# A macaron block on eight cores: ScalarE takes over the second layer norm, and the fourth group's third layer is made token by token

## The chip, the cores and the metric

The kernel runs on all 8 cores of one Trainium2 chip, the same program on each. No core talks to another. A core handles one half of one batch entry's queries: 512 tokens of its own and the 512 tokens of the other half, which it needs as keys and values. The time is device microseconds of the slowest core; the runs shown are of one kernel, 3 of them for the kernel before.

## The reference

`x` is (4, 1024, 128) float32. Three residual steps follow each other, each on a layer norm without weights (mean and variance over the 128 features, eps 1e-5):

```
def ffn(x):                                  # k0 256x512, k1 512x512, k2 512x128: booleans as +1 / -1
    h = s0 * (concat([x, -x]) @ sign(k0))
    h = 2 * relu(h)
    h = s1 * (h @ sign(k1))
    h = 2 * relu(h)
    return s2 * (h @ sign(k2))

def attn(x):
    q, k, v = x @ Wq.T + bq, x @ Wk.T + bk, x @ Wv.T + bv
    qk = q @ k.T                             # per batch entry, 1024 x 1024, no scaling
    theta = 0.5 + 0.2 * sigmoid(qk) + 0.15 * tanh(qk) + 0.1 * relu(qk)
    return (softmax(theta) @ v) @ Wo.T + bo

x = x + 0.5 * ffn(layernorm(x))
x = x + attn(layernorm(x))                   # the "second layer norm"
x = x + 0.5 * ffn(layernorm(x))
```

## The kernel before, in words

**Tiling.** The 1024 tokens of a batch entry are four groups of 256 tokens (two tiles of 128). Groups 0 and 1 are the core's own tokens, 2 and 3 the other half's. The first feed-forward net runs over all four groups. The last one runs over the core's own tokens alone, as groups 4 and 5. The attention scores are made for two key halves h and four query tiles j, each a 128 x 512 block (keys on the columns), so there are eight blocks.

**Precision.** Each operand that goes through TensorE is split into a high and a low part (`HI`, `LO`), both in the one-pass float32r format. ScalarE writes the high part out of PSUM (`h1_high`, `h2_high`, `x_high`, `key_high`, `query_high`), and VectorE the low part as the difference (`h1_low` and so on). TensorE multiplies both parts with the weights and adds them in PSUM.

**A group's first net.** `transpose_pair`, `layer_0` (8 matmuls of 128x256), `layer_1` (32), `layer_2` (8), each in steps that may be mixed with other groups' steps. `layer_2` has the weights as the stationary operand, so its result lies with the features on the partitions: `ffn_out` (ScalarE, L409) copies it out, `transpose_ffn` (two matmuls) turns it, and `residual` (VectorE, two instructions, L633) scales it and adds it to `x_sb`. `layer_2_by_token` has the tokens as the stationary operand instead. Its result is already token by token, and `residual_tile` (L640) adds it straight from PSUM. Before, only group 5 is made that way (16 matmuls of 128x128).

**A group's second layer norm.** `statistics` and `aggregate` (VectorE, two instructions each), `reciprocal_std` (GpSimd: an add and a power), and `normalise` (VectorE, two instructions, L656) give `xn`. `transpose_keys` turns it on TensorE, `key_high`, `key_low` and `key_full` write it out. `queries` folds Wq and Wk into one matrix, `values` uses Wv and Wo folded into one.

**A score block.** `scores` makes three matmuls of 128x512. From its bank `relu_max` (VectorE), `tanh_half` and `tanh_full` (ScalarE) read; `add_full` and `shift_add` (VectorE) put the terms together; `transpose_theta` (four transposes), `exps` (ScalarE) and `attend_both` (8 matmuls per block) follow. `attention_out_both` makes the new `x_sb`.

**Order.** Every engine runs a list written out by hand, in order, with semaphore waits. `nth(ORDER, key)` gives the count that a semaphore must reach, and a wait is left out where an earlier one already covers it. The eight PSUM banks are given out by the tables at L68 to L85. What the change touches: the order tables (L21 to L65), the banks, and the lists of VectorE, ScalarE, TensorE, GpSimd and one wait of SyncE ahead of the second output DMA (L294). Each step of `layer_1` needs the high or the low part of one hidden tile, so the lists decide which engine is waited for.

Of the kernel before, what the change touches and what calls it, by code (L numbers as in the profile page):

```python
# [13 lines left out]
P = 128  # L14
# [8 lines left out]
LAYER_0 = [(0, 0), (0, 1), (1, 1), (1, 0), (2, 1), (2, 0), (3, 1), (3, 0), (4, 0), (4, 1), (5, 1), (5, 0)]  # L23
LAYER_1 = [(0, 0), (0, 1), (1, 1), (1, 0), (2, 0), (2, 1), (3, 1), (3, 0), (4, 1), (4, 0), (5, 1), (5, 0)]
LAYER_2 = [0, 1, 2, 3, 4]
FFN_TRANSPOSES = [0, 1, 2, 3, 4]
KEY_TRANSPOSES = [0, 1, 2, 3]
QUERIES = [0, 1]
SCORES = [(0, 0), (0, 1), (0, 2), (0, 3), (1, 1), (1, 0), (1, 3), (1, 2)]
VALUES = [(1, 1), (1, 0), (2, 1), (0, 1), (2, 0), (0, 0), (3, 0), (3, 1)]  # L30
THETA_TRANSPOSES = [(0, 1), (0, 0), (1, 0), (1, 1), (0, 2), (1, 2), (0, 3), (1, 3)]
ATTENDS_BOTH = [0, 1, 2, 3]
X_TILE_TRANSPOSES = [(4, 0), (4, 1), (5, 0), (5, 1)]
LAYER_2_BY_TOKEN = [(5, 0), (5, 1)]
# [9 lines left out]
TANH_FULL = [(0, 0), (0, 1), (0, 2), (1, 0), (1, 1), (0, 3), (1, 2), (1, 3)]  # L44
VALUE_OUT = [1, 2, 0, 3]
EXPS = [(0, 1), (0, 0), (1, 0), (1, 1), (0, 2), (1, 2), (0, 3), (1, 3)]
STATISTICS = [(1, 0), (0, 0), (2, 0), (3, 0), (0, 1), (1, 1), (2, 1), (3, 1), (5, 2), (4, 2)]
X_LOW = [0, 1, 2, 3, 4, 5]
FIRST_DVE = [1]
MIDDLE_DVE = [0, 1, 2, 3]  # L50
H1_LOW = [(0, 0), (0, 1), (1, 1), (1, 0), (2, 1), (2, 0), (3, 1), (3, 0), (4, 0), (4, 1), (5, 1), (5, 0)]
AGGREGATES = [(1, 0), (3, 0), (0, 0), (2, 0), (0, 1), (1, 1), (2, 1), (3, 1), (4, 2), (5, 2)]
H2_LOW = [(0, 0), (0, 1), (1, 0), (1, 1), (2, 0), (2, 1), (3, 1), (3, 0), (4, 0), (4, 1), (5, 1), (5, 0)]
RESIDUALS = [0, 1, 2, 3, 4]
NORMALISED_DVE = [0, 1, 2, 3]
KEY_LOW = [0, 1, 2, 3]
QUERY_LOW = [0, 1]
RELU_MAX = [(0, 0), (0, 1), (0, 2), (1, 1), (1, 0), (1, 2), (0, 3), (1, 3)]
SHIFT_ADD = [(0, 1), (0, 0), (1, 0), (1, 1), (0, 2), (1, 2), (0, 3), (1, 3)]
THETA = [(0, 0), (0, 1), (0, 2), (1, 0), (1, 1), (1, 2), (0, 3), (1, 3)]  # L60
RECIPROCALS = [0, 1, 2, 3]
X2 = [0, 1, 2, 3]
RESIDUAL_TILES = [(5, 0), (5, 1)]
TOKEN_FACTORS = [1, 0, 2, 3, 4, 5]
# [28 lines left out]
def macaron_kernel(nc, x, w, b, bo, k0, k1, k2, s, out):  # L93
# [19 lines left out]
    with ExitStack() as ctx:  # L113
# [38 lines left out]
        xn = sb("xn", [P, 2 * NJ, D])  # L152

# [74 lines left out]
        normalised_dve = sem("normalised_dve")  # L228
# [53 lines left out]
        def _(sp):  # L282
# [11 lines left out]
            sp.wait_ge(residual_tile_done, 2)  # L294
# [4 lines left out]
        def _(pool):  # L299
# [79 lines left out]
        def _(act):  # L379
# [80 lines left out]
            act.wait_ge(z2_ps, nth(LAYER_1, 0, 1))  # L460
            h2_high(0, 1)
            act.wait_ge(z1_ps, nth(LAYER_0, 2, 0))
            h1_high(2, 0)
            act.wait_ge(z1_ps, nth(LAYER_0, 3, 1))
            h1_high(3, 1)
# [3 lines left out]
            act.wait_ge(y_ps, nth(LAYER_2, 0))  # L469
            ffn_out(0)  # L470
            act.wait_ge(z2_ps, nth(LAYER_1, 2, 0))
            h2_high(2, 0)
            h1_high(3, 0)
            act.wait_ge(z2_ps, nth(LAYER_1, 2, 1))
            h2_high(2, 1)
            act.wait_ge(y_ps, nth(LAYER_2, 1))
            ffn_out(1)
            act.wait_ge(y_ps, nth(LAYER_2, 2))
            ffn_out(2)
            query_weights_high()  # L480
# [849 lines left out]
```

## Time and profile before

| | |
|---|---|
| median of the runs shown | 70.71 us (70.55 to 70.81, 3 runs) |
| profiled execution, its own time | 70.65 us |
| span on its slowest core (core 6 of 8) | 68.5 us (cores: 67.4 to 68.5) |
| granted TensorE clock, core 6 | 0.991 |
| TensorE busy | 64.2 us, 512 instructions |
| VectorE busy | 51.9 us, 151 instructions |
| ScalarE busy | 36.5 us, 77 instructions |
| GpSimd busy | 13.9 us, 43 instructions |

The span goes from the first to the last instruction of one core. The profiled execution's own time is 2.15 us above its span. Busy time of TensorE counts the matmul records, which overlap: a matmul of 128x256 is shown 286 ns long, though the next one starts well before that. So a busy share near 100% does not tell whether matmuls followed each other as closely as they can; start times do.

### The profile page before, as it was taken

What the parts mean: (1) busy time and instruction counts of PE and PEld (TensorE: products, weight loads), DVE (VectorE), ACT (ScalarE), POOL (GpSimd) and SP (SyncE); (2) the same over time, 40 slices, a digit from 0 to 9 for tenths busy, and PEclk for the clock granted to TensorE, in tenths of its full rate; (3) what the DMA queues carried; (4) which work ended last, traced back from release to release, by engine and by line L of the source; (5) the groups of instructions that cost most, each with busy time, mean ns of one, the idle gap of its engine ahead of it and who ended that gap; (6) DMA issues with size and microseconds to landing.
All of it is one profiled execution on the core that took longest, in us unless ns stands there. A gap on an engine that the chain in (4) does not pass through costs nothing.

```text
span 68.5 us, 1362 instructions; the slowest of 8 cores (67.4 to 68.5 us)
## 1 busy us (share of the span) xinstructions
PE 64.2 (94%) x512; PEld 60.6 (89%) x512; DVE 51.9 (76%) x151; ACT 36.5 (53%) x77; POOL 13.9 (20%) x43
## 2 busy tenths in 40 slices
PE   5999999999999999999997988999999999999950
PEld 5958999999999999999984858979999999999940
DVE  0018799999149799999999999999996573754760
ACT  0723707661083653188869659999548323633500
POOL 5400061070700047682050000000000000006510
PEclk9999999999999999999999999999999999999996
DMA  0698600000000000000000000000000000000004
GB/s 0 177 218 195 166 11 10 0 0 0 0 0 0 0 5 0 10 0 0 0 5 0 0 0 0 0 0 10 0 0 0 0 0 0 0 10 0 0 10 143
DMA packets 2248, 1.66 MB, mean 24 GB/s; under 512 B 322, under 2 KB 2114, under 8 KB 2242
## 3 DMA queue, kind: packets, MB, share of 16 engines
q1 hardware_dynamic: 1826, 1.31, 7.9%
q10 hardware_dynamic: 416, 0.26, 1.2%
q8 instruction: 4, 0.07, 0.4%
q14 instruction: 2, 0.02, 0.1%
HBM read 1.31 MB, written 0.26 MB: 23 GB/s over the span
## 4 chain that ended last, share of the span: by engine, by line
PE 67%; DVE 27%; issue 1%; DVEq 0%
PE bank L948 39%; PE bank L1014 11%; PE bank L1009 6%; PE bank L1023 5%; DVE terms L671 5%; DVE h L622 4%; DVE x_sb L633 4%; DVE xn L656 3%; PE bank L916 3%; DVE stats L646 3%; DVE terms L681 3%; DVE key_t L661 2%; PE bank L927 2%; DVE mean_var L651 1%; DVE terms L676 1%
## 5 line engine op out<-in xcount | busy, mean ns | idle before, releaser
L948 PE MATMUL bank<-h,w 128*128 128x256 f32 x232 | 32.2, 286 | 0.0
L948 PEld LDWEIGHTS bank<-h,w 128*128 128x128 f32 x232 | 29.1, 189 | 0.0
L622 DVE SCALAR_TENSOR_TENSOR h<-bank,h 128x512 fp32r<-128x512 f32 x24 | 16.0, 682 | 7.4 <-ACT h L400 7.4
L400 ACT ACTIVATE h<-bank 128x512 fp32r<-128x512 f32 x24 | 13.6, 598 | 11.0 <-PE bank L948 10.7
L1014 PE MATMUL bank<-value,p_t 128*128 128x130 f32 x64 | 8.3, 277 | 0.0
L948 PE MATMUL bank<-xn_t,w 128*128 128x256 f32 x48 | 8.3, 285 | 0.0
L1014 PEld LDWEIGHTS bank<-value,p_t 128*128 128x128 f32 x64 | 7.8, 192 | 0.1
L948 PE MATMUL bank<-key_t,query_t 128*128 128x512 f32 x24 | 7.3, 421 | 0.5 <-ACT key_t L413 0.5
L332 POOL TENSOR_TENSOR token_scale<-mean_var,eps_mhalf 128x2 f32<-128x2 f32 x6 | 1.2, 195 | 32.3 <-DVE mean_var L651 32.3
L948 PEld LDWEIGHTS bank<-xn_t,w 128*128 128x128 f32 x48 | 6.7, 189 | 0.0
L436 ACT ACTIVATE p_t<-bank 128x512 f32<-128x512 f32 x8 | 4.8, 604 | 2.0 <-PE bank L1009 2.0
L676 DVE SCALAR_TENSOR_TENSOR terms<-terms,row_max,tanh_h 128x512 f32<-128x512 f32 x8 | 5.7, 744 | 0.0
L395 ACT ACTIVATE xn_t<-bank 128x256 fp32r<-128x256 f32 x6 | 2.3, 385 | 6.3 <-PE bank L916 6.2
L948 PEld LDWEIGHTS bank<-key_t,query_t 128*128 128x128 f32 x24 | 4.2, 189 | 1.3 <-ACT key_t L413 0.7
L681 DVE SCALAR_TENSOR_TENSOR terms<-tanh_f,terms 128x512 f32<-128x512 f32 x8 | 5.3, 681 | 0.0
L1009 PE MATMUL bank<-ident,terms 128*128 128x128 f32 x32 | 4.8, 275 | 0.5 <-DVE terms L676 0.4
L432 ACT ACTIVATE tanh_f<-bank 128x512 f32<-128x512 f32 x8 | 4.7, 613 | 0.7 <-DVE terms L671 0.7
L428 ACT ACTIVATE tanh_h<-bank 128x512 f32<-128x512 f32 x8 | 4.9, 610 | 0.2
L646 DVE BATCH_NORM_STATS2 stats<-x_sb 128x6 f32<-128x128 f32 x20 | 4.7, 282 | 0.1
L1009 PEld LDWEIGHTS bank<-ident,terms 128*128 128x128 f32 x32 | 3.6, 141 | 1.2 <-ACT value L424 0.8
L1023 PE MATMUL bank<-const-bfloat16-1.0 128*128 128x128 bf16 x32 | 3.7, 307 | 0.8 <-PEq L1318 0.8
L335 POOL TENSOR_TENSOR token_scale<-token_scale,eps_mhalf 128x2 f32<-128x2 f32 x6 | 4.3, 718 | 0.5
(77 smaller groups left out, 73.7 us busy)
## 6 DMA issues: line engine op xcount, KB each, us to landing
k_u<-k_dram ACTq DMA_DIRECT2D x2, 128.0 KB, 3.9
x_sb<-x_dram SPq DMA_DIRECT2D x2, 128.0 KB, 3.1
x_sb<-x_dram SPq DMA_DIRECT2D x1, 256.0 KB, 5.4
w_raw<-w_dram SPq DMA_DIRECT2D x1, 256.0 KB, 5.9
out_dram<-x_sb SPq DMA_DIRECT2D x2, 128.0 KB, 1.7
k_u<-k_dram SPq DMA_DIRECT2D x1, 128.0 KB, 3.7
k_u<-k_dram SPq DMA_DIRECT2D x1, 64.0 KB, 5.2
bo_wide<-bo_dram SPq DMA_DIRECT2D x1, 64.0 KB, 5.0
```

What stands on the lines that cost most here:

```text
L400: nc.scalar.activation(out_ap, z, ACT.Relu).then_inc(done, 1)
L428: nc.scalar.activation(tanh_h[:, h, j, :], score_ps(h, j), ACT.Tanh, scale=0.5).then_inc(tanh_half_done, 1)
L432: nc.scalar.activation(tanh_f[:, h, j, :], score_ps(h, j), ACT.Tanh).then_inc(tanh_full_done, 1)
L436: nc.scalar.activation(p_t[:, h, j, :], theta_ps(h, j), ACT.Exp, scale=K_RELU).then_inc(exps_done, 1)
L622: nc.vector.scalar_tensor_tensor(out_ap, z, 0.0, high.bitcast(F32), ALU.max, ALU.subtract).then_inc(done, 1)
L646: last = nc.vector.bn_stats(stats[:, ln, j, :], x_sb[:, j, :])
L676: nc.vector.scalar_tensor_tensor(terms[:, h, j, :], terms[:, h, j, :], row_max[:, 1, j:j + 1], tanh_h[:, h, j, :], ALU.subtract, ALU.add). ...
L681: nc.vector.scalar_tensor_tensor(terms[:, h, j, :], tanh_f[:, h, j, :], K_TANH / (K_SIGMOID / 2), terms[:, h, j, :], ALU.mult, ALU.add).th ...
L948: last = nc.tensor.matmul(out_ap, lhs, rhs, start=(n == 0 and bool(at & START)), stop=(n == len(made) - 1 and bool(at & DONE)), skip_group ...
L1009: last = nc.tensor.transpose(theta_ps(h, j)[:, cols], terms[:, h, j, cols], ident[:])
L1014: last = nc.tensor.matmul(att_both_ps(j), p_t[:, h, j, t * P:(t + 1) * P], value[:, h * NJ + t, :], start=(t == 0 and bool(at & START)), s ...
L1023: nc.tensor.matmul(bank[b_][:, 0:P], ones, ones, start=True, stop=True)
```

## The change

- **Second layer norm.** VectorE's `normalise` is gone. For each group ScalarE makes `negative_mean` (both tiles in one instruction), then `ln_shift` = -mean * rstd in one instruction of one column for each tile, waits for these two, and then makes `xn = x * rstd + ln_shift` in one 128x128 instruction for each tile. These are five instructions for a group, 20 in all.
- **Fourth group (group 3).** `layer_2(3)`, `ffn_out(3)`, `transpose_ffn(3)` and `residual(3)` are gone. `layer_2_by_token(3, 0)` and `(3, 1)` and two `residual_tile` take their place.
- **Orders and banks.** Nearly every list is in a new order, and all the bank tables are new. The one wait of SyncE counts four tiles instead of two. The 32 warm-up matmuls stay 32.

```diff
-LAYER_2_BY_TOKEN = [(5, 0), (5, 1)]
+LAYER_2_BY_TOKEN = [(3, 0), (3, 1), (5, 0), (5, 1)]
-NORMALISED_DVE = [0, 1, 2, 3]
+NEGATIVE_MEANS = [0, 1, 2, 3]
+NORMALISED_ACT = [0, 1, 2, 3]
...
+            def negative_mean(g):
+                nc.scalar.activation(neg_mean[:, unit(g)], mean_var[:, 1, unit(g), 0], ACT.Copy,
+                                     scale=-1.0).then_inc(negative_means, 1)
+
+            def normalise(g):
+                k = NORMALISED_ACT.index(g)
+                for j in TILES[g]:
+                    nc.scalar.activation(ln_shift[:, j:j + 1], rstd[:, 1, j:j + 1], ACT.Copy,
+                                         scale=neg_mean[:, j:j + 1]).then_inc(ln_shifts, 1)
+                act.wait_ge(ln_shifts, 2 * (k + 1))
+                for j in TILES[g]:
+                    last = nc.scalar.activation(xn[:, j, :], x_sb[:, j, :], ACT.Identity, bias=ln_shift[:, j:j + 1],
+                                                scale=rstd[:, 1, j:j + 1])
+                last.then_inc(normalised_act, 1)
...
-            def normalise(g):
-                for j in TILES[g]:
-                    last = nc.vector.tensor_scalar(xn[:, j, :], x_sb[:, j, :], mean_var[:, 1, j, 0:1],
-                                                   rstd[:, 1, j:j + 1], ALU.subtract, ALU.mult)
-                last.then_inc(normalised_dve, 1)
```

The lists after the change, where the prediction speaks of them (waits left out, one line for what follows each other):

```
ScalarE: ... h2_high(2,1), negative_mean(0), normalise(0), ffn_out(1), ffn_out(2), query_weights_high,
  key_high(0), negative_mean(1), h2_high(3,1), normalise(1), h2_high(3,0), key_high(1), negative_mean(2),
  query_high(0), normalise(2), key_full(0), query_high(1), negative_mean(3), key_full(1), tanh_full(0,1),
  normalise(3), key_high(2), key_full(2), key_high(3), tanh_full(0,0), tanh_full(0,2), key_full(3),
  tanh_half(0,0), value_out(0), tanh_half(0,1), tanh_half(0,2), tanh_full(1,1), value_out(3),
  tanh_full(1,0), tanh_half(1,0), value_out(2), value_out(1), exps(0,1), exps(0,0), ...
VectorE: ... residual_tile(3,0), residual_tile(3,1), statistics(3), aggregate(3), relu_max(0,1),
  query_low(1), relu_max(0,0), add_full(0,1), relu_max(0,2), key_low(2), key_low(3), add_full(0,0),
  add_full(0,2), relu_max(1,1), relu_max(1,0), shift_add(0,1), shift_add(0,0), ...
TensorE: ... layer_1(2) last step of half 1, layer_2(1) 1 step, layer_1(3) 3 steps, layer_2(1) 1 step,
  layer_2(2) 3 steps, layer_1(3) 1 step, layer_2(2) 1 step, transpose_ffn(1) ...
  transpose_keys(0), layer_1(3) 5 steps, queries(0) 1, layer_1(3) 1 step, fold_value, queries(0) 1,
  layer_2_by_token(3,0) 1 step, transpose_keys(1), queries(0) 1, layer_2_by_token(3,*) 7 steps,
  scores(0,1) 1, queries(1) 2, scores(0,1) 2, queries(1) 1, scores(0,0) 3, scores(0,2) 1,
  transpose_keys(2), scores(0,2) 2, values(0,1), values(0,0), transpose_keys(3), scores(0,3) 3,
  scores(1,0) 1, scores(1,1) 1, scores(1,0) 1, scores(1,1) 2, scores(1,0) 1, scores(1,2) 2,
  values(1,0), values(3,0), values(3,1), scores(1,3) 1, values(2,0), scores(1,3) 1, values(2,1),
  transpose_theta(0,1), values(1,1), scores(1,3) 1, transpose_theta(0,0), scores(1,2) 1,
  attend_both(0,1), attend_both(0,0), ...
```

A step of `layer_0`, `layer_1`, `layer_2` or `layer_2_by_token` is two matmuls, one of `queries` or `scores` is one; a `values` call shows as two records and `fold_query` or `fold_value` too. In the list before, from `transpose_keys(3)` to the first `attend_both` stand 13 matmuls of `scores`, three `values` and two `transpose_theta`.

## Rows read from the trace of the kernel before

**Rows 1.** The page's first part: busy us, share of the span, instructions.

```profile
PE 64.2 (94%) x512; PEld 60.6 (89%) x512; DVE 51.9 (76%) x151; ACT 36.5 (53%) x77; POOL 13.9 (20%) x43
```

**Rows 2.** Busy time in two windows of the attention: us from start, length, engines, clock, DMA.

```profile
36.00:40.00 4.00, 3.53 (x20) 2.69 (x19) 4.00 (x11) 2.86 (x8) 0.00 (x0) 1.00 0.00 0
40.00:44.00 4.00, 3.58 (x27) 2.98 (x26) 4.00 (x9) 3.85 (x9) 0.00 (x0) 1.00 0.00 0
```

**Rows 3.** Timeline of TensorE, 36.2 to 46.5: start, length, instruction, count, idle before.

```profile
36.41 0.44 PE L989 MATMUL bank<-ident,xn 128*128 128x128 f32 x2
37.33 2.36 PE L948 MATMUL bank<-key_t,query_t 128*128 128x512 f32 x9 [0.47 <-ACT key_t L413]
39.52 0.60 PE L993 MATMUL bank<-w_val,key_f 128*128 128x128 f32 x4
...
41.26 0.63 PE L1009 MATMUL bank<-ident,terms 128*128 128x128 f32 x4 [0.42 <-DVE terms L676]
...
42.62 2.12 PE L1014 MATMUL bank<-value,p_t 128*128 128x130 f32 x16
44.58 1.83 PE L1009 MATMUL bank<-ident,terms 128*128 128x128 f32 x12
46.25 0.50 PE L1014 MATMUL bank<-value,p_t 128*128 128x130 f32 x3
```

**Rows 4.** The chain that ended last, in order of time: start, us, what, count.

```profile
11.99 10.60 PE bank L948 x90
...
28.67 0.49 DVE stats L646 x2
...
34.40 0.25 DVE mean_var L651 x2
34.65 1.20 DVE terms L671 x4
...
49.82 0.90 PE bank L1014 x8
...
52.10 0.44 PE bank L1009 x4
```

**Rows 5.** Timeline of TensorE, 63.5 us to the end.

```profile
63.82 1.01 PE L948 MATMUL bank<-w,h 128*128 128x128 f32 x8
64.66 0.41 PE L984 MATMUL bank<-ident,ffn_t 128*128 128x128 f32 x2
64.83 1.09 PE L948 MATMUL bank<-w,h 128*128 128x128 f32 x8
```

**Rows 6.** Groups of instructions, shapes apart: busy us, mean ns, idle before.

```profile
L948 PE MATMUL bank<-h,w 128*128 128x256 f32 x232 | 32.2, 286 | 0.0
...
L400 ACT ACTIVATE h<-bank 128x512 fp32r<-128x512 f32 x24 | 13.6, 598 | 11.0 <-PE bank L948 10.7
...
L395 ACT ACTIVATE xn_t<-bank 128x256 fp32r<-128x256 f32 x6 | 2.3, 385 | 6.3 <-PE bank L916 6.2
...
L395 ACT ACT_TABLE_LOAD x1 | 1.3, 1283 | 1.7 <-issue 1.7
...
L384 ACT ACTIVATE w<-bank,half_sign 128x256 fp32r<-128x256 f32 x1 | 0.5, 475 | 0.3 <-PE bank L927 0.3
L388 ACT ACTIVATE wo_t<-bank 128x128 f32<-128x128 f32 x1 | 0.3, 278 | 0.1
```

**Rows 7.** Timeline of ScalarE, 30 to 46.

```profile
41.45 0.60 ACT L432 ACTIVATE tanh_f<-bank 128x512 f32<-128x512 f32 x1
41.93 0.62 ACT L436 ACTIVATE p_t<-bank 128x512 f32<-128x512 f32 x1
```

**Rows 8.** Timeline, 24.5 to 26.0: the first group's layer norm on VectorE and GpSimd.

```profile
24.57 0.24 DVE L651 BATCH_NORM_AGGREGATE mean_var<-stats 128x2 f32<-128x6 f32 x2
...
24.90 0.20 POOL L344 TENSOR_TENSOR rstd<-mean_var,eps_mhalf 128x2 f32<-128x2 f32 x1 [6.21 <-DVE mean_var L651]
...
25.92 0.35 DVE L656 TENSOR_SCALAR xn<-x_sb,mean_var,rstd 128x128 f32<-128x128 f32 x1
```

More of the change, by code:

```diff
@@ L459, in _ @@
             h1_high(2, 1)
[L460 to L465, printed above, removed]
+            h1_high(3, 0)
+            act.wait_ge(y_ps, nth(LAYER_2, 0))
+            ffn_out(0)
             h2_high(1, 1)
@@ L468, in _ @@
             h2_high(1, 0)
-            act.wait_ge(y_ps, nth(LAYER_2, 0))
-            ffn_out(0)
+            h1_high(3, 1)
             act.wait_ge(z2_ps, nth(LAYER_1, 2, 0))
             h2_high(2, 0)
-            h1_high(3, 0)
             act.wait_ge(z2_ps, nth(LAYER_1, 2, 1))
             h2_high(2, 1)
+            act.wait_ge(aggregates_done, nth(AGGREGATES, 0, 1))
+            negative_mean(0)
+            act.wait_ge(reciprocal_stds, nth(RECIPROCAL_STDS, 0))
+            act.wait_ge(negative_means, nth(NEGATIVE_MEANS, 0))
+            normalise(0)
             act.wait_ge(y_ps, nth(LAYER_2, 1))
@@ L482, in _ @@
             key_high(0)
+            act.wait_ge(aggregates_done, nth(AGGREGATES, 1, 1))
+            negative_mean(1)
             act.wait_ge(z2_ps, nth(LAYER_1, 3, 1))
             h2_high(3, 1)
+            act.wait_ge(negative_means, nth(NEGATIVE_MEANS, 1))
+            act.wait_ge(reciprocal_stds, nth(RECIPROCAL_STDS, 1))
+            normalise(1)
             act.wait_ge(z2_ps, nth(LAYER_1, 3, 0))
@@ L546, in _ @@
             act.wait_ge(relu_max_done, nth(RELU_MAX, 1, 3))
+            tanh_full(1, 3)
             tanh_half(1, 3)
@@ L692, in _ @@
             ones_row_fill()
+            dve.wait_ge(x_in[0], 16)
+            statistics(0, 0)
             dve.wait_ge(sign_ps, 1)
@@ L876, in _ @@
             attention_out_both(3)
-            dve.wait_ge(x2_done, nth(X2, 3))
-            statistics(5, 2)
+            aggregate(4, 2)
             dve.wait_ge(x_high_done, nth(X_HIGH, 5))
             x_low(5)
-            statistics(4, 2)
+            statistics(5, 2)
             dve.wait_ge(h1_high_done, nth(H1_HIGH, 5, 1))
@@ new lines, in _ @@
+            pe.wait_ge(h2_low_done, nth(H2_LOW, 0, 1))
+            layer_1(2, [(1, 0, 1, START)])
+            pe.wait_ge(last_weights_done, 1)
+            pe.wait_ge(h2_low_done, nth(H2_LOW, 0, 0))
+            layer_2(0, [(1, 0, START)])
+            layer_1(1, [(1, 2, 1, 0)])
+            layer_2(0, [(0, 0, 0)])
+            layer_1(1, [(1, 3, 0, 0)])
+            layer_0(3, [(1, 1, DONE)])
+            layer_1(1, [(1, 0, 1, 0), (1, 1, 0, DONE)])
+            layer_2(0, [(0, 1, 0)])
+            layer_1(1, [(0, 3, 0, 0), (0, 2, 1, 0)])
@@ new lines, in _ @@
+            layer_1(3, [(1, 3, 0, START)])
+            layer_1(2, [(1, 3, 0, 0)])
+            pe.wait_ge(h2_low_done, nth(H2_LOW, 1, 0))
+            layer_2(1, [(0, 1, START)])
+            layer_1(2, [(0, 1, 1, DONE)])
+            layer_2(1, [(0, 0, 0)])
+            layer_1(2, [(1, 0, 0, 0), (1, 3, 1, DONE)])
+            layer_2(1, [(1, 0, 0)])
+            layer_1(3, [(1, 1, 0, 0), (0, 1, 0, START)])
+            pe.wait_ge(h1_low_done, nth(H1_LOW, 3, 1))
+            layer_1(3, [(1, 3, 1, 0)])
```

591 lines of the change are left out of this document (298 added, 293 removed).

## The prediction

> **What bounds the kernel now.** I read the page's busy line first [rows 1]. TensorE is busy for 64.2 of 68.5 us, which looks like the bound, but its records overlap. So I turned to start times and worked out how close matmuls can follow each other. A 128x256 matmul takes 10.60 / 90 = 0.118 us of TensorE [rows 4]. A 128x512 one takes (39.52 - 37.33) / 9 = 0.243 [rows 3]. A transpose takes 0.44 / 4 = 0.11, an `attend_both` matmul 0.90 / 8 = 0.1125 [rows 4], and a by-token matmul of 128x128 (64.66 - 63.82) / 8 = 0.105 [rows 5]. The granted clock is 1.00 in the windows [rows 2], the 2.4 GHz level, so nothing is to be had there.
>
> With these the lost time can be located. The reader should compare start times with counts [rows 3]:
> - From `transpose_keys(3)` at 36.41 to the first `attend_both` at 42.62 are 6.21 us. The list has 13 score matmuls (3.16) and 16 narrow ones (1.76), 4.92 in all. Lost: 1.29.
> - 42.62 to 44.58 is 1.96 for 16 matmuls (1.80). Lost: 0.16.
> - 44.58 to 46.25 is 1.67 for 12 transposes (1.32). Lost: 0.35.
>
> That is 1.8 us, and it is nearly all that TensorE loses after its start: between 11.99 and 22.59 it runs 90 matmuls without a gap [rows 4]. The marked waits are on `key_high` (ScalarE) and on `shift_add` (VectorE). Behind the second stands a VectorE that is busy 4.00 of 4 us in both windows, while ScalarE has 2.86, then 3.85 [rows 2]. So before 40 us VectorE is the tight one; after it both are.
>
> **The fourth group by token.** Eight matmuls of 128x256 go (0.94) and two transposes (0.22); 16 of 128x128 come (16 x 0.105 = 1.68). TensorE gets 0.52 us more work, all of it in a stretch where it does not idle, so all of it counts. What it buys is latency: one ScalarE copy and one transposition leave the way to group 3's keys. `residual_tile` costs VectorE what `residual` did.
>
> **The norm leaves VectorE.** Eight instructions of 0.35 us [rows 8] go. With the overlap of about 0.1 us that neighbours have (ScalarE's, [rows 7]) this shortens VectorE's list by an estimated 2.0 us, of which only the part ahead of `relu_max(0,1)` and `shift_add(0,1)` can reach TensorE.
>
> **The norm on ScalarE.** The trace shows no one-column ACTIVATE, so I build the price from neighbours [rows 6]. 512 columns take 598 ns and 256 take 385, so 128 columns are worth 107 ns, and 278 - 107 leaves 171 ns for one column. The only ACTIVATE with a per-partition scale taken from memory (L384, 256 columns) takes 475 against 385, so such an operand costs 90 ns. `ln_shift` has one: 0.26 us. The 128x128 one has two: 0.278 + 0.18 = 0.46. Neighbours overlap by 0.12: 0.60 long, next one 0.48 later [rows 7]. For a semaphore hop I take 0.05, between nothing and the 0.09 from VectorE to GpSimd [rows 8]. From the start of `normalise` to the release of TensorE: 0.14 + 0.26 + 0.05 + 0.34 + 0.46 + 0.05 = 1.30 us, against 0.61 on VectorE. The ends are 0.76, if memory operands cost nothing, and 1.5, if nothing overlaps. I take 1.30, as L384 is the nearest row. No table load is added: one serves Copy, Identity, Tanh and Exp now (x1) [rows 6].
>
> The Trainium skill ("ScalarE: Activation LUTs", What ACT_TABLE_LOAD costs) states the same rule, that each `[128,1]` pointer operand adds about 93 ns to an ACTIVATE, and that back-to-back ACTIVATEs overlap by about 93 ns. The 90 ns of L384 agrees. By the page's smaller overlap each `normalise` would come out some 0.05 us longer than mine. It is the rule that speaks against this change.
>
> `reciprocal_std` takes 1.11 us from the end of `aggregate` (24.81) to the user (25.92) [rows 8]; `negative_mean` hides in it.
>
> **Where the 1.30 us meets TensorE.** ScalarE works in order, so what stands behind `normalise` is late too. A matmul's result is usable 0.286 - 0.118 + 0.05 = 0.22 after its slot [rows 6].
> - `normalise(0)` stands ahead of `ffn_out(1)`. From the end of the last `layer_1(2)` step: 0.22, `h2_high(2,1)` 0.48, `negative_mean` 0.22, the norm until ScalarE is free 1.13, `ffn_out` 0.44, which is 2.49. TensorE's ten steps up to `transpose_ffn(1)` are 20 x 0.118 = 2.36. Wait: 0.13.
> - `normalise(1)`. From the end of `transpose_keys(0)`: 0.22, `key_high(0)` 0.27, `negative_mean` 0.05, `h2_high(3,1)` 0.48, 1.30, which is 2.32. TensorE has 14 x 0.118 + 2 x 0.11 + 2 x 0.105 = 2.08. Wait: 0.24. Queued behind are `h2_high(3,0)` and `key_high(1)`; the by-token steps just cover them.
> - `normalise(3)`. From the end of `layer_2_by_token(3,1)`: 0.22, `residual_tile` 0.35, `statistics` 0.49, `aggregate` 0.25, two own hops 0.04, `relu_max(0,1)` with hop 0.70 (four in 1.20 and a tail) [rows 4], `tanh_full(0,1)` 0.48, 1.30, which is 3.83. TensorE has 9 x 0.243 + 3 x 0.118 + 6 x 0.11 = 3.20. Wait: 0.63. GpSimd's 1.11 ends just inside `relu_max` and `tanh_full`.
> - From there to `attend_both(0,1)` ScalarE's list is the longest. 0.11 x 2 + 0.22 to the start of `key_high(3)`, eight 512-wide at 0.48, six 256-wide at 0.265, `exps` with hop 0.65: 6.52 us. TensorE has 15 x 0.243 + 22 x 0.11 = 6.07. Wait: 0.45.
> - After that before lost 0.51; the orders there change little. With less on VectorE I take half, 0.25.
>
> Sum of the waits after: 0.13 + 0.24 + 0.63 + 0.45 + 0.25 = 1.7, against 1.8 before. The stall on `key_high(3)` goes, since three score matmuls now stand in between, and VectorE's goes; ScalarE's three come. So +0.52 of work and -0.1 of waits, +0.42 us. The tail keeps its form: eight by-token matmuls after the last `transpose_ffn`, as now [rows 5]. The profiled execution was 70.65, so 71.07; the median lies 0.06 above that execution: 71.1 us.
>
> **Start and first net.** `statistics(0)` moves ahead of `half_signs`, warm-up matmuls move between the two weight folds, and `transpose_pair(2)` comes sooner. I count these at nothing, since TensorE waits there for loads and ScalarE. The bounds are -0.2 and +0.5 us, the second being one late high or low part (0.6 us long [rows 6]) at one place.
>
> **Rivals.**
> - *ScalarE's small instructions are cheaper than rows 6 say.* With 0.76 instead of 1.30 the first two waits vanish and the third falls to 0.09; waits 0.8, so -1.0 + 0.52 = -0.5: 70.2. For it: a memory operand may be fetched while the previous instruction runs, and L384 stood alone. Against it: the two shifts and the semaphore must still pass one after the other.
> - *In between*, at 1.03 us: waits 0.36 + 0.45 + 0.25 = 1.06, -0.74 + 0.52 = -0.2: 70.5, no change to be told. The same follows from the full price and half the rest of the waits.
> - *All attention waits vanish*, as VectorE was the bound: 0.52 - 1.8 = -1.3: 69.4. Against it: ScalarE's 3.85 of 4 us in the second window.
> - *Slower still.* The orders of the first net make TensorE wait once per group where it now waits for nothing, because ScalarE does a group's copies in another order than TensorE asks. It decides once a high part is more than its low part's time late, 0.3 us at each of two places: 71.7. The gapless 10.60 us show that the old order had no such place, not that the new one has none.
>
> **How the numbers follow.** Forecast (full price) 0.40, with its own range 70.8 to 71.4; cheaper instructions 0.22; in between 0.22; all waits vanish 0.05; slower still 0.11. About 0.5% (0.35 us) is what can be told from no change here: below 70.36 is faster, above 71.06 slower. The forecast sits on the upper edge, so I give a part of it to "same". Faster: 0.05 and most of 0.22, 0.26. Slower: 0.11 and four fifths of 0.40, 0.43. Same: 0.31. The range goes from 69.9, under the cheap case, to 71.6, above the forecast's waits with 1.5 us for the norm.
>
> **What the changed profile would show.** The 128x128 ACTIVATE at 0.46 us and the shift at 0.26 (or near 0.28 and 0.17, then the cheap rival holds). Idle time of TensorE ahead of `transpose_keys(1)` and `transpose_keys(3)` released by ScalarE's `xn`. ScalarE 6 us busier (20 instructions more, one fewer), VectorE 2.7 us less. TensorE's by-token matmuls 0.105 apart. If TensorE shows no wait on `xn`, my main step is wrong; if it shows new waits ahead of 25 us, the orders of the first net decide.

## The result, and the profile after

The changed kernel takes 72.66 us, the median of 4 runs (72.39 to 72.94); the kernel before took 70.76 beside it (70.55 to 72.08, 4 runs). All ratios compare fast executions alone and leave out slow ones such as that of 72.08, over 1.5% above the fastest of the same kernel. The ratio is 1.0278, 95% interval 1.0219 to 1.0338, so the change costs 1.97 us. I had forecast 71.1, with 71.6 as the upper end. The profiled execution took 72.52 us, its span is 70.4 us on core 5, and all eight cores lie between 69.6 and 70.4. The clock is 1.00 in every window shown, so it plays no part.

The page's busy line after, to be read against [rows 1]:

```profile
PE 65.7 (93%) x518; PEld 61.8 (88%) x518; DVE 50.8 (72%) x143; ACT 41.3 (59%) x96; POOL 13.9 (20%) x43
```

By the records TensorE has 1.5 us more busy time and VectorE 1.1 less. Busy time plus idle time is the span, so TensorE's idle time rose from 4.3 to 4.7 us. That does not make the rest work: a record of 286 ns [rows 6] where the next matmul could follow after 118 hides a wait of up to 0.17 us. Start times will show such waits.

Windows after, as in [rows 2]: start and end, length, then busy time of TensorE, its weight loads, VectorE, ScalarE, GpSimd:

```profile
8.00:24.00 16.00, 16.00 (x137) 16.00 (x136) 12.10 (x36) 7.58 (x17) 4.09 (x11) 1.00 0.03 7
...
24.00:28.00 4.00, 3.85 (x33) 3.65 (x32) 2.76 (x9) 3.08 (x9) 3.03 (x7) 1.00 0.01 4
28.00:32.00 4.00, 3.66 (x31) 3.44 (x31) 3.59 (x15) 2.77 (x9) 1.12 (x4) 1.00 0.01 2
...
36.00:40.00 4.00, 3.25 (x19) 2.39 (x18) 3.26 (x9) 3.74 (x12) 0.17 (x1) 1.00 0.01 2
```

The same view of the kernel before, for the windows that [rows 2] leaves out:

```profile
8.00:24.00 16.00, 16.00 (x139) 16.00 (x138) 12.62 (x43) 7.19 (x15) 3.85 (x10) 1.00 0.03 6
24.00:28.00 4.00, 4.00 (x37) 4.00 (x37) 3.93 (x15) 1.54 (x4) 2.12 (x6) 1.00 0.01 2
28.00:32.00 4.00, 4.00 (x35) 3.96 (x34) 3.96 (x15) 2.71 (x8) 2.95 (x7) 1.00 0.02 4
```

Two things show. From 24 to 32 us TensorE now has gaps, 0.49 us of them, where it had none. And from 8 to 24 us it is busy without a gap in both kernels, but has 137 matmuls after against 139 before. No marked wait explains that second thing. The timeline of TensorE after (start, length, count, idle before) has both:

```profile
27.05 0.44 PE L1013 MATMUL bank<-ident,ffn_t 128*128 128x128 f32 x2 [0.15 <-ACT ffn_t L415]
...
31.84 0.44 PE L1018 MATMUL bank<-ident,xn 128*128 128x128 f32 x2 [0.34 <-ACT xn L436]
...
33.77 0.45 PE L977 MATMUL bank<-key_t,query_t 128*128 128x512 f32 x1
...
38.02 0.44 PE L1018 MATMUL bank<-ident,xn 128*128 128x128 f32 x2 [0.75 <-ACT xn L436]
...
44.76 2.04 PE L1043 MATMUL bank<-value,p_t 128*128 128x130 f32 x16
46.64 1.48 PE L1038 MATMUL bank<-ident,terms 128*128 128x128 f32 x12
...
59.71 6.16 PE L977 MATMUL bank<-h,w 128*128 128x256 f32 x50
65.71 1.01 PE L977 MATMUL bank<-w,h 128*128 128x128 f32 x8
```

The three rows with a mark are waits at the three places that I had named: 0.15, 0.34 and 0.75 us. The last two give the pace of the 128x256 matmuls: 6.00 us for 50 is 0.120 us each. Before, the same stretch on core 6, the slowest, ran from the first row below to 63.82 [rows 5], 5.66 us for 48, or 0.118:

```profile
58.16 5.82 PE L948 MATMUL bank<-h,w 128*128 128x256 f32 x48
```

On core 0 of the same execution of the kernel before it was 5.44 us for 48, or 0.113:

```profile
57.57 5.61 PE L948 MATMUL bank<-h,w 128*128 128x256 f32 x48
63.01 1.01 PE L948 MATMUL bank<-w,h 128*128 128x128 f32 x8
```

So before, cores differ in this stretch (0.113 on four, 0.118 on four); after, all eight have 0.120. My prediction took one pace, 0.118 from [rows 4], for both kernels.

ScalarE's new instructions, grouped by shape (busy us, mean ns):

```profile
L436 ACT ACTIVATE xn<-x_sb,ln_shift,rstd 128x128 f32<-128x128 f32 x8 | 3.5, 490 | 0.1
...
L432 ACT ACTIVATE ln_shift<-rstd,neg_mean 128x1 f32<-128x1 f32 x8 | 1.9, 290 | 0.3 <-issue 0.2
```

ScalarE's timeline at the norm of group 0:

```profile
25.04 0.20 ACT L426 ACTIVATE neg_mean<-mean_var 128x2 f32<-128x2 f32 x1
25.33 0.49 ACT L432 ACTIVATE ln_shift<-rstd,neg_mean 128x1 f32<-128x1 f32 x2
25.85 0.89 ACT L436 ACTIVATE xn<-x_sb,ln_shift,rstd 128x128 f32<-128x128 f32 x2
```

From the first shift to the end of `xn` are 1.41 us (forecast 1.30). The one-column shift takes 290 ns with its per-partition scale from memory, and `neg_mean`, two columns with constants alone, 200 ns here. The 90 ns between them is what L384 showed [rows 6]. The Trainium skill ("ScalarE: Activation LUTs", What ACT_TABLE_LOAD costs) says that each `[128,1]` pointer operand adds about 93 ns. The trace agrees, with 90.

### The profile page after: what moved, and what is told of

Same layout as the page of the kernel before. It is cut to its first block, busy times and chain, and to the rows that moved or that the text cites. A ratio compares the mean times of both kernels' runs of the same rounds, so it can differ in the third digit from the quotient of the medians.

```text
span 70.4 us, 1392 instructions; the slowest of 8 cores (69.6 to 70.4 us)
## 1 busy us (share of the span) xinstructions
PE 65.7 (93%) x518; PEld 61.8 (88%) x518; DVE 50.8 (72%) x143; ACT 41.3 (59%) x96; POOL 13.9 (20%) x43
## 4 chain that ended last, share of the span: by engine, by line
PE 79%; ACT 14%; issue 2%; DVE 1%; DVEq 0%; ACTq 0%
PE bank L977 49%; PE bank L1043 10%; PE bank L1038 5%; PE bank L1052 5%; ACT xn L436 4%; PE bank L945 2%; ACT ln_shift L432 2%; PE bank L1022 2%; ACT tanh_f L453 2%; PE bank L1013 2%; ACT key_t L419 1%; ACT h L406 1%; PE bank L956 1%; ACT key_f L423 1%; PE bank L1018 1%
## 5 line engine op out<-in xcount | busy, mean ns | idle before, releaser
L977 PE MATMUL bank<-h,w 128*128 128x256 f32 x224 | 31.4, 287 | 0.0
L977 PEld LDWEIGHTS bank<-h,w 128*128 128x128 f32 x224 | 28.4, 191 | 0.0
L977 PE MATMUL bank<-key_t,query_t 128*128 128x512 f32 x24 | 7.9, 427 | 0.1
L712 DVE SCALAR_TENSOR_TENSOR terms<-tanh_f,terms 128x512 f32<-128x512 f32 x8 | 5.3, 686 | 0.1
L1052 PEld LDWEIGHTS bank<-const-bfloat16-1.0 128*128 128x128 bf16 x32 | 3.4, 144 | 0.9 <-issue 0.7
```

The source lines that it names most:

```text
L712: nc.vector.scalar_tensor_tensor(terms[:, h, j, :], tanh_f[:, h, j, :], K_TANH / (K_SIGMOID / 2), terms[:, h, j, :], ALU.mult, ALU.add).th ...
L977: last = nc.tensor.matmul(out_ap, lhs, rhs, start=(n == 0 and bool(at & START)), stop=(n == len(made) - 1 and bool(at & DONE)), skip_group ...
L1052: nc.tensor.matmul(bank[b_][:, 0:P], ones, ones, start=True, stop=True)
```

## The experiments

I looked first for the pace, then for the waits, then for the price of each part. Ratios are to the kernel before, run on the same chip beside it. The experiments ran on several chips, so kernels of different experiments are compared by these ratios.

**The pace: what moved it?** The two new buffers `neg_mean` and `ln_shift` have 32 bytes a partition each and stand ahead of `xn_t`, `h1`, `h2`, `key_t` and `query_t`, but behind the weights `w0` to `w2`. They move the activations 64 bytes away from the weights. Counted by the buffers' sizes, each rounded up to 32 bytes, the weights start 96 bytes past a multiple of 128; the activations did so 32 past before and do so 96 past after. So the distance between the two, modulo 128, went from 64 to 0.

The two buffers alone, unused, in the kernel before:

```diff
         xn = sb("xn", [P, 2 * NJ, D])
+        neg_mean = sb("neg_mean", [P, 2 * NJ])
+        ln_shift = sb("ln_shift", [P, 2 * NJ])
```

> The kernel before, with only the two small buffers of the change (64 bytes a partition, unused) placed where the change places them, so that xn_t, h1, h2, key_t and query_t lie 64 bytes further on. In the trace of the changed kernel the 128x256 matmuls of the nets follow each other every 119.5 ns on all cores, in the one before every 113.9 to 117.5 ns. Theory A, the place of the buffers sets that pace: the pace here is about 119.5 ns and the time rises by 272 x 3 to 4 ns, 0.8 to 1.1 us. Theory B, the new order of the steps or the new banks set it: pace and time stay as before (within 0.2 us). Rival: the pace belongs to the chip or the execution; then the kernel before, timed beside it on this chip, shows the same.

Measured: 71.40 us, 1.0109 (1.0074 to 1.0145), 0.77 us slower with not one instruction changed. TensorE's timeline, 5.76 us for 48, or 0.120 each:

```profile
58.58 5.92 PE L950 MATMUL bank<-h,w 128*128 128x256 f32 x48
64.34 1.01 PE L950 MATMUL bank<-w,h 128*128 128x128 f32 x8
```

The other way round, the changed kernel with the same two lines moved behind all other buffers:

> The changed kernel, with neg_mean and ln_shift placed behind all other buffers, so that xn_t, h1, h2, key_t and query_t lie where they lay before. Theory A: the pace falls back to 114 to 117.5 ns and the time is 0.8 to 1.1 us under the changed kernel, so some 0.9 to 1.2 us above the one before. Theory B: pace 119.5 ns and the whole loss of 1.9 us stays.

Measured: 71.90 us, 1.0168 (1.0134 to 1.0201), 0.77 us less than the changed kernel. The two paces of before are back. On its core 0 it is 5.66 us for 50, or 0.113; cores 2, 5 and 6 have 0.118 in this stretch, and core 2 is the slowest:

```profile
59.20 5.83 PE L977 MATMUL bank<-h,w 128*128 128x256 f32 x50
64.86 1.01 PE L977 MATMUL bank<-w,h 128*128 128x128 f32 x8
```

Is it the activations' own address, or their distance from the weights? Four runs of the kernel before with one unused buffer (`pad = sb("pad", ...)`): 64 bytes ahead of weights and activations alike, so that both move; then 32, 128 and 96 bytes between them.

> The kernel before with an unused buffer of 64 bytes a partition placed ahead of w0, so that weights and activations both lie 64 bytes further on. With the buffer between them (the run before this) the 128x256 matmuls went from 113.9 - 117.5 ns to 119.5 ns apart. Theory A1, the distance between weights and activations sets the pace (both are read for every matmul pair, the next weights while the present columns stream): pace and time as before. Theory A2, the activations' own address sets it: 119.5 ns and 0.6 to 0.8 us slower.

> The kernel before with 32 unused bytes between weights and activations (xn_t and all behind it). If the pace follows the address with a fine grain, it lies at another value than before and than the 119.5 ns of 64 bytes, the time between 0.5 us faster and 0.8 us slower; if only the 64-byte place counts, it is one of the two paces already seen.

> The kernel before with 128 unused bytes at the same place. If the pace has a period of 128 bytes: as before, within 0.2 us, and matmuls 113.9 to 117.5 ns apart. If any displacement costs: 0.6 to 0.8 us slower.

> The kernel before with 96 unused bytes between weights and activations. Start addresses modulo 128 bytes: weights 96, activations 0. Seen so far for the distance modulo 128: 64 (before, and both shifted, and 128 more): 113.5 to 117.5 ns; 96 (32 bytes more): 117 - 118 ns; 0 (64 bytes more): 119.5 ns. If the cost falls with the distance on both sides alike, a distance of 32 gives 117 to 118 ns and 0.3 to 0.4 us more; if it is one-sided, 113.5 ns and up to 0.4 us less than before.

| distance, modulo 128 bytes | run | ratio (95%) | 128x256 matmuls apart, 9 to 20 us |
|---|---|---|---|
| 64 | kernel before | 1 | 114 ns on four cores, 118 on four |
| 64 | both moved by 64 | 0.9983 (0.9953 to 1.0013) | 114 on seven, 117 on one |
| 64 | 128 between | 1.0032 (0.9999 to 1.0065) | 113 on three, 118 on five |
| 32 | 96 between | 1.0027 (1.0005 to 1.0050) | 117 on all |
| 96 | 32 between | 1.0048 (1.0027 to 1.0069) | 118 on all |
| 0 | 64 between | 1.0109 (1.0074 to 1.0145) | 120 on all |

The distance decides, not the address: moving both changed nothing, and a full 128 bytes restored both paces. Only the distance of 0 has a clear price in time; the ratios at 32 and 96 can't be told from the one with 128 bytes between. Other engines are not the cause: in the padded kernel's trace the matmuls also follow each other every 120 ns where ScalarE, VectorE and GpSimd are all idle (16 pairs on the eight cores). The rows bear out most of the cost: the slowest core goes from 117.8 to 120.0 ns, which over the 280 such matmuls is 0.6 us of the 0.77, an estimate.

**The norm: where it is made.** The changed kernel with the norm given back to VectorE. The recorded text says of this run that the buffers are as in the kernel before. That is wrong: the two stayed in their new place, so its pace is 0.120 us and it is to be read against the changed kernel.

```diff
-            negative_mean(0)
-            act.wait_ge(reciprocal_stds, nth(RECIPROCAL_STDS, 0))
-            act.wait_ge(negative_means, nth(NEGATIVE_MEANS, 0))
-            normalise(0)
...
             h2_low(2, 1)
+            dve.wait_ge(reciprocal_stds, nth(RECIPROCAL_STDS, 0))
+            normalise(0)
...
```

> The changed kernel with the second layer norm back on VectorE (two instructions a group, in VectorE's list after h2_low(2,1), statistics(2), query_low(0) and query_low(1)), ScalarE's five instructions a group out; all other orders, the banks and the by-token third layer as changed. Buffers as in the kernel before. The waits on xn in the changed kernel's trace are 0.15 + 0.34 + 0.75 us, 1.2 in all. If ScalarE's norm is what costs, this is 1.0 to 1.3 us faster than the run with the moved buffers beside it. Rival, VectorE's relief was worth as much: within 0.3 us of it.

Measured: 72.07 us, 1.0191 (1.0167 to 1.0215), 0.6 us better than the changed kernel. The same kernel without the two buffers, which leaves the by-token layer, the orders and the banks:

> The changed kernel with the norm back on VectorE, as in e3_norm_dve, and now with the two small buffers gone, so that xn_t and what follows lie where they lay before (in e3_norm_dve they still lay 64 bytes further on, as in the changed kernel). What is left of the change is the by-token third layer, the orders and the banks. If the parts add up, this is 0.7 to 0.8 us under e3_norm_dve, so 0.4 to 0.7 us over the kernel before, of which 0.52 is the added work of TensorE. If it is as fast as before or faster, the orders pay for the by-token work.

Measured: 71.21 us, 1.0078 (1.0051 to 1.0106). Its TensorE marks 0.26 us of waiting on `x_sb` and 0.45 on `key_t`, both by VectorE. With e2 (1.0168) this gives the price of the norm on ScalarE at the good pace: 0.9% or 0.64 us. That is a net price. TensorE's list is the same in both, and in this run (core 4) `transpose_keys(3)` and the first `attend_both` start at

```profile
36.34 0.38 PE L992 MATMUL bank<-ident,xn 128*128 128x128 f32 x2
...
43.58 2.06 PE L1017 MATMUL bank<-value,p_t 128*128 128x130 f32 x16
```

These are 7.24 us, on every core within 0.02, against 6.73 in e2 (its rows stand below): VectorE's relief is worth 0.51 there. From `transpose_ffn(0)` (20.97) to `transpose_keys(3)` it is 15.37 us against 16.70 in e2, so ScalarE's norm loses 1.33 ahead of it.

The norm on ScalarE alone, in the kernel before with its old orders:

> The kernel before with the second layer norm of all four groups on ScalarE and nothing else changed: same orders, same banks, third layer of group 3 as before; the two small buffers lie behind all others. From the 0.49 us and 0.29 us that the changed trace shows for these instructions the way from reciprocal_std to xn is 1.4 us instead of 0.6. If the norm's place alone explains the loss: 0.8 to 1.3 us slower than before. Rival, with these orders VectorE's relief (2 us of its list) pays for it: within 0.3 us of before.

Measured: 77.03 us over four runs; the ratio is that of the two at 76.32 and 76.45, 1.0805 (1.0765 to 1.0844), so 5.7 us slower where I had expected about one. TensorE's timeline:

```profile
27.80 0.44 PE L1010 MATMUL bank<-ident,ffn_t 128*128 128x128 f32 x2 [1.80 <-ACT ffn_t L414]
...
33.44 0.44 PE L1015 MATMUL bank<-ident,xn 128*128 128x128 f32 x2 [1.14 <-ACT xn L435]
```

Three more waits follow, marked 1.13, 0.68 and 0.81 us. Each is on a ScalarE result that stands in or behind a norm. In the first group ScalarE also stands idle, 0.22 us for the mean and 0.86 for `rstd`, with `ffn_out(1)` behind it in its list. The new orders, with by-token in them, save 4.5 us of this (8.05% against 1.68% for e2). Where I put the norm in the old lists is part of this number, and no other place was tried.

**The norm: which part of it.** The kernel of e2 without the shifts: `ln_shift`'s two instructions and the wait behind them are left out and `neg_mean` is the bias, so the norm's shift isn't computed.

```diff
                 for j in TILES[g]:
-                    nc.scalar.activation(ln_shift[:, j:j + 1], rstd[:, 1, j:j + 1], ACT.Copy,
-                                         scale=neg_mean[:, j:j + 1]).then_inc(ln_shifts, 1)
-                act.wait_ge(ln_shifts, 2 * (k + 1))
-                for j in TILES[g]:
-                    last = nc.scalar.activation(xn[:, j, :], x_sb[:, j, :], ACT.Identity, bias=ln_shift[:, j:j + 1],
+                    last = nc.scalar.activation(xn[:, j, :], x_sb[:, j, :], ACT.Identity, bias=neg_mean[:, j:j + 1],
                                                 scale=rstd[:, 1, j:j + 1])
```

> The changed kernel with the small buffers behind all others (as e2_after_moved), and without the two ln_shift instructions a group and ScalarE's wait for them: the 128x128 instruction takes neg_mean as its bias, so the norm's values are not the reference's. It measures what the length of ScalarE's norm costs. From the end of reciprocal_std to xn it falls by about 0.5 us. Theory, by the sum of the prediction: the waits on xn and ffn_t (0.27 + 0.35 + 0.75 in e2_after_moved) fall to 0 + 0 + 0.25, so 0.9 to 1.2 us faster than e2_after_moved, about level with before. Rival: another engine's chain lies just behind, as taking ScalarE's norm off altogether gave only 0.64: 0.4 to 0.6 us faster.

Measured: 70.19 us, 0.9930 (0.9894 to 0.9966), 1.7 us less than e2, more than I had expected. I then made the shifts elsewhere, so that the kernel computes the whole reference:

```diff
+                pool.wait_ge(reciprocal_stds, k + 1)
+                pool.wait_ge(negative_means, k + 1)
+                nc.gpsimd.tensor_tensor(ln_shift[:, n], neg_mean[:, n], rstd[:, 1, n],
+                                        ALU.mult).then_inc(ln_shifts, 1)
...
-                for j in TILES[g]:
-                    nc.scalar.activation(ln_shift[:, j:j + 1], rstd[:, 1, j:j + 1], ACT.Copy,
-                                         scale=neg_mean[:, j:j + 1]).then_inc(ln_shifts, 1)
-                act.wait_ge(ln_shifts, 2 * (k + 1))
+                act.wait_ge(ln_shifts, k + 1)
```

> The changed kernel with neg_mean and ln_shift behind all other buffers, and with ln_shift = neg_mean * rstd made on GpSimd, right behind the power that makes rstd, in one instruction per group of two tiles; ScalarE keeps neg_mean and the two xn of a group and loses two one-column instructions and one wait on itself per group. Theory A, the length of ScalarE's list ahead of what the matmuls need: without the shifts this kernel took 70.19 us, so with them elsewhere 70.2 to 70.6 us, ratio to the kernel before 0.993 to 0.998, and no idle of TensorE above 0.3 us at xn. Theory B, the chain mean to xn counts from end to end: GpSimd's multiply (0.2 to 0.3 us with its two waits) stands in the chain where 0.5 us of ScalarE stood, so about half of the gain is given back: 71.0 to 71.4 us, ratio 1.003 to 1.009.

Measured: 70.90 us, 1.0052 (1.0030 to 1.0074), 0.8 us less than e2 and 0.9 more than h1. So the chain from the mean to `xn` counts, as theory B had it: half of the gain is given back. Against e5, with the norm on VectorE (1.0078), k1 is ahead by less than the two intervals tell apart.

Where it lies is seen in TensorE's timeline at five landmarks that all three kernels share: `transpose_ffn(0)`, `transpose_ffn(1)`, `transpose_keys(1)`, `transpose_keys(3)` and the first `attend_both`. Cores reach the first of them up to 0.8 us apart, so only the intervals between starts are to be compared. First e2:

```profile
20.82 0.38 PE L1013 MATMUL bank<-ident,ffn_t 128*128 128x128 f32 x2
...
26.55 0.44 PE L1013 MATMUL bank<-ident,ffn_t 128*128 128x128 f32 x2 [0.27 <-ACT ffn_t L415]
...
31.33 0.44 PE L1018 MATMUL bank<-ident,xn 128*128 128x128 f32 x2 [0.35 <-ACT xn L436]
...
37.52 0.44 PE L1018 MATMUL bank<-ident,xn 128*128 128x128 f32 x2 [0.75 <-ACT xn L436]
...
44.25 2.03 PE L1043 MATMUL bank<-value,p_t 128*128 128x130 f32 x16
```

Without the shifts (h1, core 2):

```profile
20.10 0.38 PE L1009 MATMUL bank<-ident,ffn_t 128*128 128x128 f32 x2
...
25.40 0.38 PE L1009 MATMUL bank<-ident,ffn_t 128*128 128x128 f32 x2
...
29.61 0.44 PE L1014 MATMUL bank<-ident,xn 128*128 128x128 f32 x2
...
34.97 0.44 PE L1014 MATMUL bank<-ident,xn 128*128 128x128 f32 x2
...
41.70 2.03 PE L1039 MATMUL bank<-value,p_t 128*128 128x130 f32 x16
```

With the shifts on GpSimd (k1):

```profile
20.71 0.38 PE L1006 MATMUL bank<-ident,ffn_t 128*128 128x128 f32 x2
...
26.19 0.44 PE L1006 MATMUL bank<-ident,ffn_t 128*128 128x128 f32 x2
...
30.67 0.44 PE L1011 MATMUL bank<-ident,xn 128*128 128x128 f32 x2
...
36.24 0.44 PE L1011 MATMUL bank<-ident,xn 128*128 128x128 f32 x2
...
42.97 2.03 PE L1036 MATMUL bank<-value,p_t 128*128 128x130 f32 x16
```

| interval (us) | h1 | k1 | e2 | changed kernel |
|---|---|---|---|---|
| to `transpose_ffn(1)` | 5.30 | 5.48 | 5.73 | 5.79 |
| to `transpose_keys(1)` | 4.21 | 4.48 | 4.78 | 4.78 |
| to `transpose_keys(3)` | 5.36 | 5.57 | 6.19 | 6.18 |
| to the first `attend_both` | 6.73 | 6.73 | 6.73 | 6.74 |

They repeat on the other cores within 0.03 us, but for one core of h1 with 5.41 and one or two of each with 0.02 more in the first row. The first one of h1 is TensorE's own work: 44 matmuls at 0.115 and two transposes are 5.3. So, against h1, ScalarE's shifts delay TensorE by 0.43, 0.57 and 0.83, together 1.83 us, while the marks at the same places in e2 show 0.27 + 0.35 + 0.75 = 1.37. Through GpSimd it is 0.18, 0.27 and 0.21, together 0.66, with no mark on TensorE's row at all. The row of its weight loads has them in k1, 0.23, 0.21 and, the last:

```profile
36.24 0.20 PEld L1011 LDWEIGHTS bank<-ident,xn 128*128 128x128 f32 x2 [0.32 <-ACT xn L437]
```

I also tried the order: in e2, `normalise(3)` ahead of `tanh_full(0,1)`.

```diff
-            act.wait_ge(relu_max_done, nth(RELU_MAX, 0, 1))
-            tanh_full(0, 1)
             act.wait_ge(negative_means, nth(NEGATIVE_MEANS, 3))
             act.wait_ge(reciprocal_stds, nth(RECIPROCAL_STDS, 3))
             normalise(3)
+            act.wait_ge(relu_max_done, nth(RELU_MAX, 0, 1))
+            tanh_full(0, 1)
```

> The changed kernel with the small buffers behind all others, and normalise(3) ahead of tanh_full(0,1) in ScalarE's list. In the trace normalise(3) starts when tanh_full(0,1) lets it, and TensorE waits 0.75 us for its xn. Theory: this wait falls by up to 0.48 (GpSimd's rstd is ready some 0.1 to 0.2 us before) and the time by 0.2 to 0.45 us against e2_after_moved. Rival: add_full(0,1) on VectorE, now later, holds relu_max(0,2) and key_low(2), and gives it back: within 0.15 us.

Measured: 72.66 us, 1.0280 (1.0244 to 1.0317), 0.8 slower than e2 where I had expected a gain. TensorE's wait on `xn` fell only to 0.59 us, and VectorE now waits 1.69 us for the tanh that was put back (marked at L712). TensorE then gets `key_t` from VectorE 0.36 us late. The tanh had been filling ScalarE's time until `rstd` came, and cost 0.16 us where it stood.

**The by-token layer.** In the kernel before, that alone (`layer_2_by_token(3, ...)` and `residual_tile` for `layer_2(3)`, `ffn_out(3)`, `transpose_ffn(3)`, `residual(3)`):

> The kernel before with the third layer of group 3 made token by token and nothing else: the 16 matmuls stand where layer_2(3) stood, in banks 1 and 3, ffn_out(3) and transpose_ffn(3) are out, two residual_tile in the place of residual. Norm on VectorE, orders and buffers as before. Theory: TensorE's work grows by 0.52 us where it never idles, and nothing is gained, because the marked waits after it are on key_high(3) and shift_add: 0.3 to 0.6 us slower. Rival: the shorter way to group 3's keys pays for it, since VectorE's list is bound there: within 0.2 us of before or faster. If the first holds, the 0.55 us of e5_norm_dve_old_place is this part, and the new orders and banks are worth nothing by themselves.

Measured: 71.44 us, 1.0104 (1.0064 to 1.0143), 0.73 us slower. TensorE's marked waits are the ones of before (0.47 on `key_t`, 0.41 on `terms`), but start times show that not all of it is added work. In the kernel before, `transpose_keys(1)` and `transpose_keys(2)` (the third starts at 36.41 [rows 3]):

```profile
29.98 0.38 PE L989 MATMUL bank<-ident,xn 128*128 128x128 f32 x2
...
32.69 0.38 PE L989 MATMUL bank<-ident,xn 128*128 128x128 f32 x2
```

In this run all three:

```profile
30.19 0.38 PE L989 MATMUL bank<-ident,xn 128*128 128x128 f32 x2
...
33.45 0.38 PE L989 MATMUL bank<-ident,xn 128*128 128x128 f32 x2
...
37.40 0.44 PE L989 MATMUL bank<-ident,xn 128*128 128x128 f32 x2
```

and one row of VectorE:

```profile
33.48 0.29 DVE L611 TENSOR_TENSOR w_val<-bank,bo_wide 128x128 f32<-128x128 f32 x1 [0.72 <-PE bank L941]
```

The first interval holds the by-token matmuls: 3.26 us for 2.71, so 0.55 of work. The second holds none: 3.95 for 3.72, so 0.23 of a wait without a mark. VectorE, held by `fold_value` behind the longer layer, makes `residual_tile(3,1)` later (it ends at 34.62), and TensorE's next `scores`, which wait for it, start at 34.68.

Then the reverse, in the new orders: k1 with group 3's third layer as it was, `ffn_out(3)` on ScalarE behind `query_high(0)`.

> The kernel with the shifts on GpSimd and the two buffers behind all others (1.0052 of the kernel before), and in it the third layer of group 3 as in the kernel before: 4 matmuls with the weights stationary and two transposes in place of the 8 by token, ffn_out(3) on ScalarE between query_high(0) and the norm of group 2, and a residual over both tiles. Theory A, by-token is added TensorE work and nothing else (0.73 us when it was added alone): TensorE loses it here too, 70.2 to 70.5 us, ratio 0.993 to 0.998. Theory B, in the new orders by-token pays by the round trip that it saves (ScalarE copy 0.39 us, two transposes, and their hand-overs, ahead of the statistics and the norm of group 3): the wait at transpose_keys(3) grows by what the work shrinks, and ScalarE's list grows by 0.39 us: ratio 1.002 to 1.010.

Measured: 71.69 us, 1.0157 (1.0119 to 1.0196), 0.74 us slower than k1. Six matmuls fewer and yet slower: theory B again, by more than it had expected. TensorE's timeline:

```profile
35.99 0.74 PE L970 MATMUL bank<-key_t,query_t 128*128 128x512 f32 x2 [0.41 <-DVE query_t L693]
...
37.30 0.44 PE L1011 MATMUL bank<-ident,xn 128*128 128x128 f32 x2
...
44.03 2.03 PE L1036 MATMUL bank<-value,p_t 128*128 128x130 f32 x16
```

From `transpose_ffn(0)` (20.95 here, 20.71 in k1) to `transpose_keys(3)` are 16.35 us against 15.53, 0.82 more, and the last stretch is again 6.73 us. VectorE's `aggregate(3)`, here and then in k1:

```profile
34.77 0.25 DVE L683 BATCH_NORM_AGGREGATE mean_var<-stats 128x2 f32<-128x6 f32 x2
```

```profile
33.71 0.25 DVE L681 BATCH_NORM_AGGREGATE mean_var<-stats 128x2 f32<-128x6 f32 x2
```

Behind `transpose_keys(1)` (30.94 and 30.67) that is 3.83 us against 3.04, 0.79 later. The same layer costs 0.73 us in the old orders and saves 0.74 in these (with the places that I gave `ffn_out(3)` and its transposes, the only ones tried). The rows fit the reading that here the end hangs on how early group 3 has its statistics.

## Why the prediction was wrong

The sum of the runs, as differences of ratios: the place of the two buffers 0.77 us (changed kernel against e2), the norm on ScalarE 0.64 (e2 against e5), by-token layer, orders and banks together 0.55 (e5). That is 1.96 of 1.97. The three are links of one chain of kernels, so they have to add up. What checks them is that the buffers cost the same 0.77 in the old orders (e1) and 0.80 with the norm on VectorE (e3 against e5).

- **Two steps failed, and either alone puts the time above my range. The first is the pace.** I took 0.118 us for a 128x256 matmul from [rows 4] and used it for both kernels. It is 0.120 on every core after. The diff shows two buffers allocated ahead of `xn_t`; I listed what each edit issues, and did not ask what it moves. This is 0.77 us, and without it the time would have been 71.9, still above my range.
- **The second is the size of the waits behind the three norms. They were right in place, but just over half the size.** The marks (0.15, 0.34, 0.75) flatter my 0.13, 0.24 and 0.63. What I had computed was the delay against TensorE's own work, and by intervals against h1 it is 0.43, 0.57 and 0.83: 1.83 us for 1.00. The norm is 0.11 longer than I priced it, three times over, 0.33. The third wait can be followed in the changed kernel: 33.77 to 38.02 is 4.25 us where I had 3.83, and against my 3.20 of work 1.05 is lost, more than against h1, which waits there itself. Up to the tanh my times hold, but the first shift starts 0.35 us after the tanh's slot of 0.48 (the tanh starts at 35.74), with an idle time of ScalarE that names no releaser:

```profile
36.57 0.48 ACT L432 ACTIVATE ln_shift<-rstd,neg_mean 128x1 f32<-128x1 f32 x2 [0.23 <-issue]
```

What holds it there stays open.

- **The term "ScalarE's list to `attend_both(0,1)`", 0.45**: the stretch of 6.73 us less TensorE's own 6.07 is 0.66. It was mis-sized. With the norm on VectorE (e5) the same stretch takes 7.24, so the list is not ScalarE's alone. After it I gave 0.25; in the changed kernel 44.76 to 46.64 is 1.88 for 1.80 of work, 0.08 lost, and the first part of the theta transposes loses nothing that I can read.
- **The price of the norm, 1.30 us**: 1.41 by the timeline. The shift was 0.29 for 0.26, `xn` 0.49 for 0.46. The cheap rival (0.28 and 0.17) fell.
- **By-token, 0.52 us**: 0.73 alone, of which 0.55 is work, as priced, and 0.2 a later `residual_tile(3,1)`. I had called it pure work. In the new orders it is worth more than its work.
- **"VectorE's stall goes"** paid 0.51 us behind `transpose_keys(3)` (e5 against e2), and the waits ahead of it took 1.33. I set 1.8 us of waits before against 1.7 after. VectorE has 3.26 us of work where it had 4.00 in window 36 to 40, but TensorE 3.25 instead of 3.53: part of the relief met a later `xn`.
- **Busy time**: ScalarE has 4.8 us more (forecast 6), VectorE 1.1 less (forecast 2.7 by records that overlap).
- **The start** was rightly counted at nothing, and "slower still" at the first net did not occur: 8 to 24 us has no gap.

With the waits at their measured size (1.83 + 0.66 + 0.08 = 2.57, against 1.8 before) and my 0.52 for by-token, the sum is +1.29 at the old pace, where e2 measured 1.19; with the pace 2.06, measured 1.97. That is closer than the terms deserve: with 0.73 for by-token, or 1.05 for the third wait, it would be 0.2 more each.

What stays open: why a core has one of two paces, 113 or 118 ns, at the distance of 64 bytes, as the cores that have it change from run to run, and a core changes within one (core 4 of the kernel before: 118 from 12 to 24 us, 113 from 58 on). And no kernel here beats the one before while computing the whole reference: k1, the best of the new ones, is 0.4 us slower.

## What to carry to other kernels

A new buffer is an edit of every buffer behind it. In a kernel like this one, which TensorE bounds, put small scratch buffers behind the operands of its matmuls, and compare the pace, (next start - start) / count, of a gapless row before and after. Where a chain of small instructions crosses to another engine, count it from end to end: 0.5 us of shifts cost 1.7 us here (e2 against h1), since it came due three times. Measure such a delay by the interval between two landmarks in both kernels, not by the idle mark.

## What the hardware showed that I had not expected

Back-to-back float32r matmuls of 128x256 follow each other every 113 to 118 ns when stationary and moving operand lie 64 bytes apart modulo 128, every 117 at 32, 118 at 96 and 120 at 0. The Trainium skill ("SBUF — State Buffer", Who interferes with whom) gives TensorE two independent read ports, one for the moving operand and one for weight loads, and says that TensorE never waits on anyone. As far as other engines go, no run here speaks against it. But TensorE's pace depends on where its two operands lie to each other: with nothing changed but 64 bytes of distance, eight cores went to 120 ns and the kernel lost 0.77 us. By what path the weight loads and the matmuls meet, no run here shows.
